# A four-layer graph network on one core: a second pair of softmax buffers for the iterations at either end, and new engine turns

**Trace summary.** The page is one execution under the profiler, slowest core; times in us unless marked ns, Lnnn a source line. Parts: engine busy times, 40 slices in busy tenths (PEclk is TensorE's granted clock), DMA queues, the critical chain, the costliest instruction groups (busy, mean ns, idle before and its releaser), DMA issues. The chain is left out here.

```text
span 2550.8 us, 36879 instructions
## 1 busy us (share of the span) xinstructions
PE 2223.5 (87%) x11922; PEld 1435.1 (56%) x11922; DVE 1794.2 (70%) x4563; ACT 1490.1 (58%) x3397; POOL 237.1 (9%) x183
## 2 busy tenths in 40 slices
PE   6567788989989898999989898999989898987766
PEld 5235365665656565565756565565756565564534
DVE  3667867777787877777787887777787787745242
ACT  2434747667483847657484847657484756654432
POOL 0001010010102010010102010010102010001000
PEclk9679899999999999999999999999999999998888
DMA  5533634535252533525253544525253543402020
GB/s 168 137 83 92 139 77 98 126 77 127 72 137 69 128 96 92 133 67 132 64 137 81 121 95 99 130 64 139 63 138 82 118 98 91 116 25 50 25 50 17
DMA packets 250207, 245.62 MB, mean 96 GB/s; under 512 B 28320, under 2 KB 244640, under 8 KB 249632
## 3 DMA queue, kind: packets, MB, share of 16 engines
q1 hardware_dynamic: 250016, 243.27, 39.7%
HBM read 16.66 MB, written 8.39 MB: 10 GB/s over the span
## 5 line engine op out<-in xcount | busy, mean ns | idle before, releaser
L703 PE MATMUL b_ring<-ptb,whb 128*128 128x512 f32 x1024 | 466.6, 607 | 44.9 <-issue 41.4
L1101 DVE STREAM_TRANSPOSE Sg<-Zg 128x512 f32<-128x512 f32 x576 | 376.3, 691 | 157.2 <-DMA ptg<-Sg 149.2
L883 ACT ACTIVATE Zg<-Zg,GQ 128x512 f32<-128x512 f32 x512 | 367.9, 720 | 135.0 <-DVE GQ L1091 134.6
L1091 DVE CUSTOM_DVE_ANT_1 Zg<-s_ring,mask 128x512 f32<-128x512 f32 x512 | 326.8, 680 | 39.3 <-PE s_ring L719 39.0
L703 PEld LDWEIGHTS b_ring<-ptb,whb 128*128 128x128 f32 x1024 | 193.5, 194 | 275.0 <-issue 270.2
L630 PE MATMUL b_ring<-W,xtb 128*128 128x258 f32 x1024 | 262.3, 395 | 29.0 <-ACT Zb L864 13.6
L630 PEld LDWEIGHTS b_ring<-W,xtb 128*128 128x128 f32 x1024 | 183.5, 191 | 127.4 <-issue 34.9
L1083 DVE CUSTOM_DVE_ANT_1 Zb<-Zb,mask 128x512 f32<-128x512 f32 x256 | 168.9, 680 | 101.4 <-ACT Zb L864 101.4
L849 ACT ACTIVATE whb<-b_ring 128x258 f32<-128x258 f32 x320 | 121.5, 385 | 202.1 <-PE b_ring L640 172.5
L640 PE MATMUL b_ring<-W,ht 128*128 128x258 f32 x1024 | 230.5, 383 | 2.5 <-issue 2.5
L872 ACT ACTIVATE Zb<-Zb,Gb 128x512 f32<-128x512 f32 x256 | 183.3, 733 | 49.5 <-DVE Gb L1083 49.2
(11 more groups left out here) (146 smaller groups left out, 3563.2 us busy)
## 6 DMA issues: line engine op xcount, KB each, us to landing
ptg<-Sg SPq DMA_DIRECT2D x1152, 128.0 KB, 2.7
ptb<-Sb SPq DMA_DIRECT2D x512, 128.0 KB, 2.7
x_in<-x_dram SPq DMA_DIRECT2D x16, 512.0 KB, 3.2
out_dram<-ob SPq DMA_DIRECT2D x16, 512.0 KB, 2.6
W<-w_dram SPq DMA_DIRECT2D x2, 1024.0 KB, 11.8
Zb<-adj_dram SPq DMA_DIRECT2D x1, 1024.0 KB, 6.0
ht<-w3t_dram SPq DMA_DIRECT2D x1, 1024.0 KB, 5.9
ht<-w4t_dram SPq DMA_DIRECT2D x1, 1024.0 KB, 8.8
```

Of the source, the lines that this page charges most:

```text
L703: last = pe.matmul(job.bank[:, :], whb[:, h % 2, j, k * P:(k + 1) * P], back_pt("b", b, h)[:, :, :, j, :].rearrange("p a t r -> p t a r"), ...
L883: act.activation(z, z, ACT.Exp, bias=GQ[:, q % 2, g:g + 1], scale=-1.0, accum_out=zs1[:, t, HG * m + g:HG * m + g + 1]).then_inc(probs["g" ...
L1091: dve.tensor_tensor_reduce(by_c(Z["g"][:, g, :]), by_c(job.bank[:, :]), in_order(mask[:, t, :]), -SCALE, 3e38, ALU.add, ALU.min, GQ[:, q % ...
L1101: dve.transpose(S[part][:, half, :, tile].rearrange("p c j r -> p c (j r)"), by_c(Z[part][:, t])).then_inc(turned(part, n, t)[0], 1)
```

**Starting point.**

| what | value |
|---|---|
| time, median of 3 runs (lowest to highest) | 2560.98 us (2555.4 to 2561.7) |
| the profiled execution's own time, and its span | 2552.62 us, 2550.8 us |
| mean granted TensorE clock (1 is full speed) | 0.961 |
| PE busy | 2223.5 us (87%) |
| DVE busy | 1794.2 us (70%) |
| ACT busy | 1490.1 us (58%) |
| transposing DMAs ptg<-Sg, ptb<-Sb | 1152 and 512, 2.7 us each from issue to landing |

**Reference program.**

```python
x = layernorm(x + L0(x))   # one head: softmax over neighbours of leaky(s_i + t_j), 128 columns, joined with h
x = layernorm(x + L1(x))   # eight heads of scaled dot-product attention, 32 columns each
x = layernorm(x + L2(x))   # one head: softmax over neighbours of leaky(s_i + t_j), 256 columns
x = layernorm(x + L3(x))   # four heads of 256 columns, elu, one more head over 1024 columns, elu, FFN, layernorm

# one head of L0, L2 and L3 (Wh = x @ W; f1, f2 = Wh @ a's halves)
e    = leaky_relu(f1[:, None] + f2[None, :])
attn = softmax(where(adj > 0, e, -inf))
out  = attn @ Wh
```

**Modification.** The buffers are the same; who uses which is chosen anew. In the first two graphs (0 and 1) the odd rounds of layer 1 go to the pair `b`, so that its rounds alternate between the pairs. In iterations 14, 15 and 16, part c and the odd heads of part b go to the pair `g`, the even heads stay in `b`. Everywhere else the choice is that of before. A user of a pair waits for the one ahead of it in the same pair. In iteration -1 part f also uses the pair `b`, ahead of g's odd rounds. The product of layer 1 waits for the DMAs of the last round in each pair.

The turns change too: the filling iterations -3, -2 and -1 get a list each in place of one for all three, and all other lists are new; the one for iterations 1 to 13 (`middle`) differs from that of before by moves of single steps. In the new lists for 14 to 16 only the parts that run there appear. Cut to the core (of the lists, those of the filling and of iteration 15, and some of 1 to 13):

```diff
-PHASES = ("begin", "first", "middle", "late", "last", "end")
+SPLIT_ROUNDS = (0, 1)
+PHASES = ("begin0", "begin1", "begin2", "first", "middle", "late", "last", "end")
 TURNS = {
...
+    "begin1": {
+        "sp": "17g 2a",
+        "pe": "16g 2a 2g 3a 4g 1a",
+        "act": "32g 1a 1g 1a 2g 1a 1g 9a 1g",
+        "pool": "4g 1a 1g",
+        "dve": "78g 1a 1g 7a 5g 1a 4g 1a 1g",
+    },
+    "begin2": {
+        "sp": "17g 2a",
+        "pe": "5f 1g 1f 4g 1f 4g 2f 1g 4f 5g 1a 1g 1a 2g 1a 1g 2a 3g 1a",
...
     "middle": {
         "sp": "6g 2b 3g 2b 4g 2b 4g 2b 2a 1e",
-        "pe": "4c 1b 1f 1b 2c 1f 1g 1f 1g 1c 6g 2c 1g 2c 1g 1c 1b 1g 5b 1g 3b 3f 1b 1e 1b 1g 3b 2g 1f 1g 3b 1g 2f "
-              "2b 2f 3b 1g 2b 1a 1e 1b 1a 2b 2f 1b 1a 1b 1a 1g 2e 1g 1e 1a 1g 1e 1g 3b 1a",
+        "pe": "4c 1b 1f 1b 2c 1f 2g 1f 1c 6g 2c 1g 2c 1g 1c 1b 1g 5b 1g 3b 2f 2b 1f 1e 1g 3b 2g 1f 2b 1g 2b 1g 2f "
+              "1b 2f 3b 1g 1b 1a 1b 1e 1b 1a 2b 2f 1b 1a 1b 1a 1g 2e 1g 1e 1a 1g 1b 1g 1e 2b 1a",
...
     "last": {
-        "sp": "2g 2b 2g 1b 1g 1b 1a 9g 2b 2g 1a 2b 1e 1g",
-        "pe": "1c 1f 1c 2f 1g 2c 1a 1c 1f 1c 2b 3c 1f 3c 1b 2g 1f 3b 1g 5b 2e 1b 1g 1f 1g 1e 2b 1g 1b 2g 1b 1g 2a "
-              "1b 1e 2b 1e 1g 1f 2g 1a 1e 4b 2g 1f 1a 1b 1g 1b 1f 1g 2b 1f 2g 1b 1f 1g 5b 1f 1b 1a 2g",
...
+        "sp": "8b 1e",
+        "pe": "6c 2b 6c 9b 2e 2b 1e 8b 1e 7b 2e 6b",
+        "act": "8c 1b 3c 1b 8c 9b 1c 3b 1e 3b 1e 12b 1e 19b 1e 14b",
+        "pool": "1b 3e",
+        "dve": "5c 2b 1c 31b 1e 1b 2e 2b 3e 3b 3e 5b 1e 1b 3e 1b 1e 2b 3e",
     },
...
-        def zbuf(part):
-            return Z[part]
-        front = [key for b in range(B) for key in [("a", b, 0)] + [("g", b, q) for q in range(ROUNDS)]]
-        back = [(p, t + AHEAD[p], h) for t in ITERATIONS for p, h in BACK_ORDER if 0 <= t + AHEAD[p] < B]
+        def pair(part, b, h):
+            t = b - AHEAD[part]
+            if part == "g" and b in SPLIT_ROUNDS and h % 2 == 1:
+                return "b"
+            if t >= B - 2 and (part == "c" or part == "b" and h % 2 == 1):
+                return "g"
+            return "g" if part in "ag" else "b"
+
+        in_turn = [(p, t + AHEAD[p], h) for t in ITERATIONS
+                   for p, h in (("f", 9),) * (t < 0) + tuple(("g", q) for q in range(ROUNDS)) + (("a", 0),) +
+                   tuple(key for key in BACK_ORDER if t >= 0 or key[0] != "f") if 0 <= t + AHEAD[p] < B]
+        back = [key for key in in_turn if key[0] in "fbc"]
+        users = {which_pair: [key for key in in_turn if pair(*key) == which_pair] for which_pair in "gb"}
...
+        def zbuf(part, b, h):
+            return Z[pair(part, b, h)]
+        def sbuf(part, b, h):
+            return S[pair(part, b, h)]
 
         def before(part, b, h):
-            users = front if part in "ag" else back
-            n = users.index((part, b, h))
-            return users[n - 1] if n else None
+            keys = users[pair(part, b, h)]
+            n = keys.index((part, b, h))
+            return keys[n - 1] if n else None
...
             def hattn(m, b):
-                for half in range(2):
-                    pe.wait_ge(*moved("g", turn_number("g", b, T * m + T - 1), half))
+                last = {pair("g", b, q): q for q in range(T * m, T * (m + 1))}
+                for p, q in last.items():
+                    for half in range(2):
+                        pe.wait_ge(*moved(p, turn_number("g", b, q), half))
```

More of the change, by code:

```diff
@@ L80 @@
 BACK_ORDER = (("c", H3), ("b", 0), ("b", 1), ("f", 9), ("b", 2), ("b", 3))
-PHASES = ("begin", "first", "middle", "late", "last", "end")
+SPLIT_ROUNDS = (0, 1)
+PHASES = ("begin0", "begin1", "begin2", "first", "middle", "late", "last", "end")
 TURNS = {
-    "begin": {
[13 rows of a table removed]
+    "begin0": {
+        "sp": "2a",
+        "pe": "6a",
+        "act": "12a",
+        "pool": "1a",
+        "dve": "10a",
+    },
[5 more added lines that the diff above has]
+        "dve": "78g 1a 1g 7a 5g 1a 4g 1a 1g",
+    },
+    "begin2": {
+        "sp": "17g 2a",
+        "pe": "5f 1g 1f 4g 1f 4g 2f 1g 4f 5g 1a 1g 1a 2g 1a 1g 2a 3g 1a",
+        "act": "1f 1g 1f 1g 5f 1g 4f 4g 3f 3g 1f 25g 2a 2g 10a",
+        "pool": "2g 1f 2g 1a 1g",
+        "dve": "1g 1f 7g 2f 1g 1f 1g 1f 1g 1f 1g 1f 2g 1f 13g 1f 1g 2f 2g 1f 6g 1f 6g 1f 2g 1f 2g 1f 33g 6a 1g 3a 2g "
+               "1f 7g 1a",
     },
     "first": {
[13 rows of a table removed]
[9 rows of a table added]
     },
@@ L117 @@
         "sp": "6g 2b 3g 2b 4g 2b 4g 2b 2a 1e",
[9 rows of a table removed]
[9 rows of a table added]
     },
     "late": {
[11 rows of a table removed]
+        "sp": "8b 1e",
+        "pe": "5c 1b 1f 1c 1f 1b 2f 1c 1f 5c 5b 1f 4b 1f 1b 1f 1b 1f 2b 2f 1b 1e 5b 1f 2b 1f 1e 4b 1e 1b 1e 3b 1e "
+              "1b 1e 2b",
+        "act": "4c 1b 4c 1f 3c 1f 1b 7c 1b 1f 1b 1c 12b 1f 2b 4f 1c 1f 3b 1f 4b 1f 2b 2f 2b 1f 1b 1f 6b 1e 9b 1e 2b "
+               "1e 4b 1e 11b",
+        "pool": "1b 2e 1f 1e",
+        "dve": "2c 1f 3c 1b 1f 3b 1f 2b 1f 3b 1f 1b 1f 1b 1f 3b 1f 1c 8b 1f 22b 1e 1b 1e 1f 6e 1b 1e 2b 3e 2f 1e 1f "
+               "1e 3f 2e 1f 1e",
     },
     "last": {
[11 rows of a table removed]
+        "sp": "8b 1e",
+        "pe": "6c 2b 6c 9b 2e 2b 1e 8b 1e 7b 2e 6b",
+        "act": "8c 1b 3c 1b 8c 9b 1c 3b 1e 3b 1e 12b 1e 19b 1e 14b",
+        "pool": "1b 3e",
+        "dve": "5c 2b 1c 31b 1e 1b 2e 2b 3e 3b 3e 5b 1e 1b 3e 1b 1e 2b 3e",
     },
     "end": {
[13 rows of a table removed]
+        "sp": "1e",
+        "pe": "12c 6e",
+        "act": "20c 4e",
+        "pool": "3e",
+        "dve": "6c 17e",
     },
@@ L173, in phase @@
     if t <= 0:
-        return "first" if t == 0 else "begin"
+        return "first" if t == 0 else f"begin{t + 3}"
     return "middle" if t < B - 2 else ("late", "last", "end")[t - B + 2]
@@ L305, in graph_layers @@
         S = {p: sb(f"S{p}", [P, 2, G4, T // 2, T, Q]) for p in "gb"}
-        for tiles in (Z, S):
-            tiles["a"], tiles["f"], tiles["c"] = tiles["g"], tiles["b"], tiles["b"]
         G, ZS, RZ = ({p: sb(f"{n}{p}", [P, 2 if p == "b" else 1, T]) for p in "afbc"} for n in ("G", "ZS", "RZ"))
@@ L354, in which @@
             return h % 2 if part == "b" else 0
-        def zbuf(part):
-            return Z[part]
-        front = [key for b in range(B) for key in [("a", b, 0)] + [("g", b, q) for q in range(ROUNDS)]]
-        back = [(p, t + AHEAD[p], h) for t in ITERATIONS for p, h in BACK_ORDER if 0 <= t + AHEAD[p] < B]
-        number_in_s = {key: n for users in (front, back)
-                       for n, key in enumerate(key for key in users if key[0] not in PE_TURNED)}
+        def pair(part, b, h):
[10 more added lines that the diff above has]
+        users = {which_pair: [key for key in in_turn if pair(*key) == which_pair] for which_pair in "gb"}
+        number_in_s = {key: n for keys in users.values()
+                       for n, key in enumerate(key for key in keys if key[0] not in PE_TURNED)}
+        def zbuf(part, b, h):
+            return Z[pair(part, b, h)]
+        def sbuf(part, b, h):
+            return S[pair(part, b, h)]
         def before(part, b, h):
-            users = front if part in "ag" else back
-            n = users.index((part, b, h))
-            return users[n - 1] if n else None
+            keys = users[pair(part, b, h)]
+            n = keys.index((part, b, h))
+            return keys[n - 1] if n else None
         def back_pt(part, b, h):
@@ L410, in before_in_z, with turned, moved @@
                 return job.full, job.count
-            return turned(last[0], turn_number(*last), t)
-        def turned(part, n, t):
-            return (s_turned_g if part in "ag" else s_turned_b), T * n + t + 1
-        def moved(part, n, half):
-            return (s_moved_g if part in "ag" else s_moved_b)[half], 16 * G4 * (n + 1)
+            return turned(pair(*last), turn_number(*last), t)
+        def turned(p, n, t):
+            return (s_turned_g if p == "g" else s_turned_b), T * n + t + 1
+        def moved(p, n, half):
+            return (s_moved_g if p == "g" else s_moved_b)[half], 16 * G4 * (n + 1)
         def slope(part):
@@ L503, in steps @@
                             tiles = slice(T // 2 * half, T // 2 * (half + 1))
-                            sp.wait_ge(*turned(part, n, tiles.stop - 1))
+                            sp.wait_ge(*turned(pair(part, b, h), n, tiles.stop - 1))
                             for a in range(G4):
                                 sp.dma_start(dst[:, a, tiles].rearrange("p t j r -> p (t j r)"),
-                                             S[part][Q * a:Q * (a + 1), half].rearrange("p c t j r -> p (c t j r)")
-                                             ).then_inc(moved(part, n, half)[0], 16)
+                                             sbuf(part, b, h)[Q * a:Q * (a + 1), half]
+                                             .rearrange("p c t j r -> p (c t j r)")
```

(31 more changed lines are left out.)

**Effect.** Change in run time: -0.41%.

| | kernel before | kernel after |
|---|---|---|
| time, median of 7 runs (lowest to highest) | 2561.7 us (2554.2 to 2565.6) | 2550.7 us (2546.2 to 2555.6) |
| the profiled execution: time, span | 2552.6 us, 2550.8 us | 2555.6 us, 2553.8 us |
| mean granted TensorE clock in it | 0.961 | 0.955 |

The ratio is 0.9959 (95% interval 0.9945 to 0.9973): 11 us faster (7 to 14). The two profiled executions don't show that difference. The one of before was faster than all seven timed runs of its kernel and the one of after was the slowest of seven, so their spans stand 3 us the wrong way round. The profiles are good for where a wait went, and their sums are not.

The account below looks back on a forecast made before the run. TensorE was taken to bound the full iterations, and the latency of successive softmaxes the two ends. Filling 12, emptying waits 25 and clock 4 summed to 41 us, from 2561 to 2520 us, range 2488 to 2552 us.

Parts of the forecast that it names:

- the filling: While the pipeline fills: most of VectorE's 16.3 us wait for the DMAs out of S reaches the end, 12 us gained.
- the emptying: While the pipeline empties: two thirds of TensorE's 37.4 us of waits hidden, 25 us, plus 4 us of clock.
- the thirteen full iterations: About 1,850 us of the span, bound by TensorE: buffers don't act, turns differ by single moves, nothing counted.
- The step that failed: Emptying end: with odd heads in the other pair, a head's logits, exponentials and turns fit during the previous product; 25 us.
- The waits named in the forecast: TensorE at the emptying end: 25.4 us for the reciprocals ending a head's turns, 12.0 us ahead of the heads' products.
- The forecast's other reading: Emptying end: TensorE's 12.0 us ahead of the heads' products was read as caused by the DMAs into ptb.
- The step that was mis-sized: Filling: VectorE paces the rounds, so most of its 16.3 us wait, say 12 us, should reach the end.
- The way to the other side that the forecast named: Iterations 0 to 13 cost 3 us each and part f delays iteration -1: 45 us together, 2570 us; chance of slower 0.07.
- the ring of banks: Iterations 0 to 13: new lists' order fits TensorE's banks worse, costing 3 us each; overall chance of slower 0.07.
- The clock at the ends: Fewer gaps at the emptying end should lift TensorE's clock of 0.85, for 4 us.

**Why the forecast was right in direction and far too large.**

The forecast was 41 us: 12 from the filling, 29 from the emptying (25 of waits and 4 of clock), nothing from the thirteen full iterations. The change gave 11 us (ratio 0.9959, 0.9945 to 0.9973). With only the filling part of it in the old kernel, only the emptying part, or only the new list for iterations 1 to 13, the kernel gains 7, 11 and -6 us. That 2550.7 us lies 1.3 us inside the range of 2488 to 2552 us is luck: the waits that the larger part of the forecast was built on did not move.

**The main cause.** The step that failed is that with the odd heads of layer 3 in a second pair of buffers a head's turns would be done during the product of the head before. The buffers allow that and the order of VectorE's steps forbids it: the turns of head h+1 (VectorE's transposes into S, which the reciprocal and the DMAs follow) stood behind the outputs of head h, which wait for that product. With the second pair TensorE waited 26.5 us for the reciprocals and 15.8 us ahead of the products in the emptying end, against 26.4 and 14.1 us without it. Moving the turns of head h+1 ahead of the outputs of head h in graphs 14 and 15, and nothing else, brought the two waits of the changed kernel from 42.3 us together to 22.3 (11.4 and 5.0 at the reciprocals, 5.9 ahead of the products) and its time from 2550.7 to 2537.1 us (ratio to before 0.9915, 0.9896 to 0.9935, against 0.9959). The same move in the old kernel, with one pair and the old lists, gave 17 us (0.9934, 0.9913 to 0.9956), more than the 11 us of the whole change, though the two intervals just overlap. In the single profiles the emptying end took 426.8 us before, 420.5 us changed, 409.1 us with the turns first in the old kernel, 396.9 us with both. So the profiles show the 29 us that were forecast (426.8 to 396.9), for two changes of which this was one; the timed runs show 22 us for both, with the filling and the new list for iterations 1 to 13 included. The move does not end the waits: where a head's exponentials end only with the product of the head before, its turns come no earlier than that. A look at the order of the stages would have shown it, as would the row itself: a wait for a reciprocal of VectorE asks what VectorE did just ahead of it, and that was elu and outputs.

The Trainium skill, page "Perfetto Trace Analysis", section "Optimization Strategy", says that the same gap coming again and again can mean that there are too few buffers for the next tile. Here the longest gap of 7.1 us came again with twice the buffers and fell to 5.0 us with the order, so in this case the measurement points to another cause.

**The gain at the emptying end that did come** is 11 us (0.9958, 0.9943 to 0.9973, with the emptying part alone), in place of 29. The waits named in the forecast have no part in it (40.5 us before, 40.6 with that part alone). TensorE's idle time at this end fell by 6 us and its matmul time by 4 in the profile with that part alone, and which waits those 6 us were is open. The new lists for these iterations, which hold only the parts that run there, and the pairs came together; taking them apart was not tried. By my reading of the lists they can't run with one pair there, since a head's logits would wait for tiles that are freed only behind them; no run shows that.

The forecast's other reading, that the wait ahead of the heads' products is one for the DMAs into ptb, holds where it can be followed: in the changed kernel, for head 3 of the last graph, the last of them landed at 2483.0 us and the product that had waited 4.5 us started there. Those DMAs start behind the turns, so this wait moved with the order as well (15.8 to 5.9 us).

**The filling** was forecast at 12 us and gave 7 (0.9973, 0.9960 to 0.9986, alone). The wait that was read, 16.3 us of VectorE for the DMAs out of S, did go. The step that was mis-sized is that most of it, 12 us, would reach the end. VectorE's turns came 5 us apart in place of 6.1, and SyncE, issuing without a pause, took 5.1 us or more for the eight DMAs of a round, so no round could gain more than about 1 us. From the first turn of graph 0's rounds to their second product it took 58.5 us before and 53.8 changed (53.3 to 53.9 in three profiles with the rounds in both pairs; 58.4 to 58.9 in five with one pair, one of them with the new lists). So the pair was worth 5 us there. For graph 1 the same stretch took 61.3 and 60.8 us, and between the two graphs the 5 us were lost again (38.9 and 44.8 us from that product to graph 1's first turn). VectorE waited 17.9 us in two places for scores that stand behind a product in TensorE's order. With layer 1's rounds put back into one pair the wait was 18.5 us again and the kernel 4 us slower, with overlapping intervals. Where the filling's 7 us come in is not shown: layer 2 of graph 0 was through at 233.0 us in place of 224.7 and layer 3 of that graph began later (239.3 in place of 233.1 us), while layer 2 of graph 1 was through at 332.4 in place of 351.9 us.

**The thirteen full iterations** were counted as zero, because the turns differ there by moves of single steps. They cost 6 us (1.0023, 1.0007 to 1.0038, with that list alone). TensorE's idle time hardly changed (119.6 to 120.7 us over twelve iterations with that list alone); its matmuls took 10 us longer, because it was granted 1.2 in place of 2.4 GHz for 24 to 31 us in place of 3 to 10. The new list has one wait of 1.98 us in each iteration where the old had 0.6, and in the changed kernel six of the eight falls of the clock came within 6 us of it. That points to the wait as the cause of the half clock and doesn't show it, as no run changed the wait by itself. The way to the other side that the forecast named, a list that costs time in iterations 0 to 13, was thus real in part and got too little weight; it named the ring of banks as its means, and it was the clock. Its own sum was off too: 2520 us and 45 us are 2565 us and not 2570.

**The clock at the ends** was forecast to give 4 us. In iteration 15 it went from 0.85 to 0.87 and in the filling it fell by 0.02 to 0.03. For the same matmuls of the whole emptying end TensorE took 330.9 us before, 329.4 in the changed kernel and 327.1 with the emptying part alone, 1.5 to 4 us less in single profiles; no run separates the clock's share of the time.

**What to carry to other kernels.**

A second buffer is worth what the order of each engine's steps lets it be worth: before counting a wait as hidden, follow the engine that is waited for and see whether its step stands behind something that needs the very work it is to overlap. When a wait of one engine is taken away, ask which engine in the chain has the next longest period, here the issuing of DMAs at 5.1 us a round under turns at 6.1. And a change of 0.4% isn't read from two single profiles: run each part alone, compare several profiles for what varies by itself, and count times from an event that both kernels share. The product at 86.7 us looked as late as the one at 86.6, and counted from the first turn it was 2.2 us earlier.

**What was not expected of the hardware.**

- Moving a few steps in a loop that keeps TensorE 93% busy changed its clock. With the new list for iterations 1 to 13 alone, idle time grew by 1 us over twelve iterations (119.6 to 120.7 us) and the time at 1.2 GHz, half clock, rose from 3.4 to 30.7 us; over all profiles it is 3 to 10 us with the old list and 24 to 31 with the new one. No gap of TensorE was longer than 2.2 us in either of these two profiles. So in these profiles the amount of idle time doesn't tell the two lists apart; how it is laid out may.
- Issuing is slower than it looks beside a landing time of 2.7 us: a DMA occupied SyncE for 0.61 us (median), so the eight of one round took longer to issue than one takes to land.
- The same instructions up to the reciprocal that ends layer 3's last head of graph 0 took 395.4 us in one profile and 400.0 us in another. In the first 39 us two of the eight profiles had less than 1 us at half clock and six had 17 to 19 us. It did not decide the length: the two with none have 395.4 and 395.6 us, and the shortest, 389.2 us, had 17 us of it.
